# The update stage of a graph network: node tables in blocks of five tiles, a new order of the vector products, and outer products shared between ScalarE and VectorE

## The diff under test

The message tables are loaded, added and copied in five blocks of five tiles, the first ahead of the weights, each later one while the tiles of the block before run; VectorE does the additions of a block inside the tile loop, in the third tile of the block before. The loop over tiles is unrolled by five. The product's columns and the scaled weights are laid out with the summed index innermost, so GpSimd's fold and VectorE's sum read runs of 32 contiguous elements. Of the 64x64 outer products VectorE makes the first 32 rows in one instruction; ScalarE makes the other 32 as 32 scaled copies of 64 columns, eight after each of its first four quad copies. GpSimd no longer adds its two products; VectorE adds both to its own.

```diff
+        raw_Y = part(YW)
+        zbuf = [raw_Y[0:P], part(YW)[0:P]]
+        NJ, NBLOCK = 5, NT // 5
+        tab5 = [part(NJ * D)[0:P].rearrange("p (j c) -> p j c", j=NJ) for _ in range(T)]
...
         def tiles(eng, body):
-            body(Group(0, 0, 1))
-            with eng.Fori(0, NT - 1) as i:
-                body(Group(i, 1, 1))
+            for u in range(NJ):
+                body(Group(0, u, NJ, NT))
+            with eng.Fori(0, NBLOCK - 2) as i:
+                for u in range(NJ):
+                    body(Group(i, NJ + u, NJ, NT))
+            for u in range(NJ):
+                body(Group(0, NT - NJ + u, NJ, NT))
...
             def _(sp):
-                for k in range(T):
-                    sp.dma_start(tab5[k], aggs[k][0:N, :].rearrange("(p j) c -> p j c", p=P)).then_inc(aggs_loaded, 16)
+                def load(c):
+                    wait(sp, cats_made, c.back(1))
+                    for k in range(T):
+                        rows_v = aggs[k][0:N, :].rearrange("(p j) c -> p j c", p=P)
+                        sp.dma_start(tab5[k], rows_v[:, bass.ds(c.number(NJ), NJ), :]).then_inc(aggs_loaded.sem, 16)
+                load(Group(0, 0, 1, NBLOCK))
...
+                for c in range(1, NBLOCK):
+                    load(Group(0, c, 1, NBLOCK))
...
             def _(pool):
-                    wait(pool, q_rest, j, 1)
-                    nc.gpsimd.tensor_tensor(q_part[0], q_part[0], q_part[1], ALU.add).then_inc(q_rest.sem, 1)
                     for k in range(3):
-                        zk = zbuf[k % 2]
+                        zk = zbuf[k % 2].rearrange("p (w s) -> p w s", s=2 * CV)
                         wait(pool, z_made, j, k)
-                        nc.gpsimd.tensor_tensor(zk[:, 0:YW // 2], zk[:, 0:YW // 2], zk[:, YW // 2:YW],
+                        nc.gpsimd.tensor_tensor(zk[:, :, 0:CV], zk[:, :, 0:CV], zk[:, :, CV:2 * CV],
                                                 ALU.add).then_inc(z_halved.sem, 1)
...
             def _(dve):
+                def take_block(c):
+                    wait(dve, aggs_loaded, c)
+                    agg = tab5[0]
+                    for k in range(1, T):
+                        if k > 1:
+                            wait(dve, aggs_added, c, k - 2)
+                        o = agg if k < T - 1 else tab5[T - 1]
+                        nc.vector.tensor_tensor(o, agg, tab5[k], ALU.add).then_inc(aggs_added.sem, 1)
...
-                def q000(j, half):
+                def q000(j):
                     n = CS // 2
-                    if half == 0:
-                        wait(dve, q_turned, j.back(1))
+                    wait(dve, q_turned, j.back(1), 3)
+                    l, r = outer_product(of(x0a0, j, slice(0, n)), of(x0a0, j, slice(CS, 2 * CS)))
+                    nc.vector.tensor_tensor(q[:, 0:n * CS].rearrange("p (u v) -> p u v", u=n), l, r, ALU.mult).then_inc(q000_made.sem, 1)
...
-                                            zbuf[k % 2][:, 0:YW // 2].rearrange("p (s w) -> p w s", w=CV).unsqueeze(1),
+                                            zbuf[k % 2].rearrange("p (w s) -> p w s", s=2 * CV)[:, :, 0:CV].unsqueeze(1),
                                             AX.X, ALU.add).then_inc(z_summed.sem, 1)
...
                 def body(j):
-                    q000(j, 0)
+                    u = j.off % NJ
+                    if u == 0:
+                        wait(dve, cats_made, block_of(j))
+                    if u == 2 and block_of(j).ahead(1).exists():
+                        take_block(block_of(j).ahead(1))
+                    q000(j)
...
-                    q000(j, 1)
-                    wait(dve, q110_made, j.back(1))
+                    wait(dve, q_turned, j.back(1))
...
-                    wait(dve, q_rest, j)
-                    nc.vector.tensor_tensor(q[:, Q0:Q0 + Q1], q[:, Q0:Q0 + Q1], q_part[0], ALU.add).then_inc(q110_made.sem, 1)
+                    for k in range(2):
+                        if k:
+                            wait(dve, q110_made, j, 0)
+                        else:
+                            wait(dve, q_started, j)
+                        wait(dve, q_rest, j, k)
+                        nc.vector.tensor_tensor(q[:, Q0:Q0 + Q1], q[:, Q0:Q0 + Q1], q_part[k], ALU.add).then_inc(q110_made.sem, 1)
...
             def _(act):
+                def scaled_rows(j, k):
+                    wait(act, q_turned, j.back(1), k)
+                    for u in range(8 * k, 8 * k + 8):
+                        nc.scalar.activation(q[:, CS * u:CS * (u + 1)], cat_tile[:, CS:2 * CS], ACT.Copy,
+                                             scale=cat_tile[:, u:u + 1]).then_inc(rows_made.sem, 1)
                 def body(j):
                     take(j)
+                    wait(act, tile_taken, j, 0)
                     for k in range(QUADS):
...
                         keep(qT[k % 3], ps[:, 4 + k % 2, 0:W], q_kept)
+                        if k < 4:
+                            scaled_rows(j, 4 + k)
...
                 def turn_quad(j, k):
-                    if k in (0, 4):
-                        wait(pe, q000_made, j, k // 4)
+                    if k == 0:
+                        wait(pe, q000_made, j)
+                    elif 4 <= k < 8:
+                        wait(pe, rows_made, j, 8 * (k - 4) + 7)
```

More of the change, by code:

```diff
@@ L1879, in build @@
         qT = [part(W) for _ in range(3)]
-        tabs_at = cut["at"]
         q = part(Q0 + Q1)[0:P]
         q_part = [part(Q1)[0:P] for _ in range(2)]
[L1883 to L1886, removed]
+        raw_Y = part(YW)
+        zbuf = [raw_Y[0:P], part(YW)[0:P]]
+        NJ, NBLOCK = 5, NT // 5
+        tab5 = [part(NJ * D)[0:P].rearrange("p (j c) -> p j c", j=NJ) for _ in range(T)]
+        cleared5, scaled5, aggs_loaded = sem("cleared5"), sem("scaled5"), event("aggs_loaded", 16 * T)
         weights5_loaded = Count(sem("weights5_loaded"), 16)
-        dve5, x_copied, both_made, cats_made = sem("dve5"), sem("x_copied"), sem("both_made"), sem("cats_made")
-        tile_taken = event("tile_taken", 2)
+        dve5, x_copied, both_made = sem("dve5"), sem("x_copied"), sem("both_made")
+        aggs_added, cats_made, x1_copied = event("aggs_added", T - 1), event("cats_made", 4), sem("x1_copied")
+        tile_taken, rows_made = event("tile_taken", 2), event("rows_made", CS // 2)
         cat_turned, cat_kept, y_made = event("cat_turned", 2), event("cat_kept", 2), event("y_made")
-        q000_made, q_started, q_rest, q110_made = event("q000_made", 2), event("q_started"), event("q_rest", 3), event("q110_made")
+        q000_made, q_started, q_rest, q110_made = event("q000_made"), event("q_started"), event("q_rest", 2), event("q110_made", 2)
         q_turned, q_kept, q_used = event("q_turned", QUADS), event("q_kept", QUADS), event("q_used", QUADS)
@@ L1897, in tiles, with block_of @@
         def tiles(eng, body):
-            body(Group(0, 0, 1))
-            with eng.Fori(0, NT - 1) as i:
-                body(Group(i, 1, 1))
+            for u in range(NJ):
[5 more added lines that the diff above has]
+                body(Group(0, NT - NJ + u, NJ, NT))
+        def block_of(j):
+            return Group(j.i, j.off // NJ, 1, NBLOCK)
         def of(array, j, *at):
@@ L1914, in _ @@
             def _(sp):
-                for k in range(T):
-                    sp.dma_start(tab5[k], aggs[k][0:N, :].rearrange("(p j) c -> p j c", p=P)).then_inc(aggs_loaded, 16)
-                sp.wait_ge(cleared5, 1)
+                def load(c):
[4 more added lines that the diff above has]
+                load(Group(0, 0, 1, NBLOCK))
+                sp.wait_ge(cleared5, 2)
                 ld = lambda a, b: weights5_loaded(sp.dma_start(a, b, allow_slow_non_contiguous=True))
@@ L1923, in _ @@
                         ld(wQ[k * v:(k + 1) * v, at * CS:(at + n) * CS].rearrange("p (c w) -> p c w", c=n), us[k])
-                ld(wY[0:CS, 0:YW // 2], w["wu011"].rearrange("u v w -> u (v w)"))
-                ld(wY[CS:2 * CS, YW // 2:YW].rearrange("p (u w) -> p u w", u=CV), w["wu101"].rearrange("u v w -> v u w"))
+                ld(raw_Y[0:CS, 0:YW // 2], w["wu011"].rearrange("u v w -> u (v w)"))
+                ld(raw_Y[CS:2 * CS, YW // 2:YW].rearrange("p (u w) -> p u w", u=CV), w["wu101"].rearrange("u v w -> v u w"))
                 ld(wLA[0:CS, 0:CS], w["lu0"])
@@ L1934, in _ @@
             def _(pool):
+                nc.gpsimd.memset(raw_Y, 0.0).then_inc(cleared5, 1)
                 nc.gpsimd.memset(room[:, w5_at:w5_end], 0.0).then_inc(cleared5, 1)
-                pool.wait_ge(cats_made, 7)
+                pool.wait_ge(x_copied, 1 + 3)
+                pool.wait_ge(scaled5, 5)
                 def body(j):
+                    if j.off % NJ == 0:
+                        wait(pool, cats_made, block_of(j))
                     for k in (1, 2):
@@ L1959, in _ @@
                 dv = Count(dve5)
[L1960 to L1967, removed]
+                def take_block(c):
```

(54 more changed lines are left out.)

## The computation

```python
agg = jax.ops.segment_sum(msgs, row, num_segments=N)
a0, a1 = _split(agg)
x0, x1 = _split(node_features)
out0 = (einsum('eu,ev,uvw->ew', x0, a0, wu000)
        + INV_SQRT3 * einsum('euk,evk,uvw->ew', x1, a1, wu110)) / sqrt(fan0)
out1 = (einsum('eu,evk,uvw->ewk', x0, a1, wu011)
        + einsum('euk,ev,uvw->ewk', x1, a0, wu101)) / sqrt(fan1)
d0, d1 = _lin(x0, x1, lu0, lu1)
return node_features + _merge(out0 + d0, out1 + d1)
```

## Baseline

| what | value |
|---|---|
| median time of 3 runs | 4777.38 us |
| the profiled execution's own time | 4779.15 us |
| its span | 4777.4 us |
| whole span, busy: PE / DVE / ACT / POOL | 3722.4 / 3048.2 / 2062.7 / 2513.7 us |
| the stretch 4250 to 4750 us of the last stage, busy: PE / DVE / ACT / POOL | 416.34 / 496.69 / 166.01 / 430.86 us |
| granted TensorE clock in that stretch (mean) | 0.91 |

### Its profile

How to read it: one execution, slowest core, us unless ns; L and a number is a source line. 1 busy time by engine, 2 the same in 40 slices (tenths; PEclk the granted TensorE clock), 3 DMA queues, 4 the chain that set the end, 5 groups by cost and what they waited for, 6 DMA issues and landing times. The chain is left out here.

```text
span 4777.4 us, 84160 instructions
## 1 busy us (share of the span) xinstructions
PE 3722.4 (78%) x18810; PEld 2267.0 (47%) x18810; DVE 3048.2 (64%) x7700; ACT 2062.7 (43%) x7619; POOL 2513.7 (53%) x1973
## 2 busy tenths in 40 slices
PE   2687775999999999999999982356878877178886
PEld 2466663444444444454444441234555555145554
DVE  9066663666656666665666650402988888299998
ACT  0244443555455455545555540112666666233332
POOL 0077776444444444434444412122888888378886
PEclk9999999899989999989999985556999999689988
DMA  2211111122222222222222212014999999400000
GB/s 65 75 21 21 21 21 38 43 54 54 53 54 55 52 53 54 57 49 52 55 54 53 54 34 83 26 34 107 203 199 194 201 198 196 102 9 0 0 0 17
DMA packets 403929, 323.64 MB, mean 68 GB/s; under 512 B 183715, under 2 KB 333682, under 8 KB 402431
## 3 DMA queue, kind: packets, MB, share of 16 engines
q1 hardware_dynamic: 282929, 204.55, 15.2%
q0 software_dynamic: 120752, 116.79, 13.8%
HBM read 215.37 MB, written 105.72 MB: 67 GB/s over the span
## 5 line engine op out<-in xcount | busy, mean ns | idle before, releaser
L948 POOL DMA_INDIRECT room<-src_rows,room x416 | 405.3, 974 | 988.8 <-DMA room<-in_order 713.8
L1157 ACT ACTIVATE room<-ps 128x164 f32<-128x164 f32 (+7 forms) x1105 | 431.0, 409 | 883.0 <-PE ps L1367 423.9
L1665 POOL DMA_INDIRECT aggs<-room x416 | 658.5, 1583 | 159.0 <-issue 72.9
L1002 DVE TENSOR_TENSOR room<-ps,room 128x512 f32<-128x512 f32 x520 | 328.9, 682 | 354.3 <-PE ps L1274 354.3
L948 POOL DMA_INDIRECT room<-dst_rows,room x416 | 462.3, 1111 | 140.4 <-issue 140.4
L991 DVE SCALAR_TENSOR_TENSOR room<-ps,room 128x128 f32<-128x128 f32 (+1 forms) x1664 | 452.7, 335 | 111.5 <-PE ps L1291 92.0
L723 POOL DMA_INDIRECT in_order<-room x416 | 405.1, 974 | 186.4 <-issue 114.8
L1291 PE MATMUL ps<-room 96*128 96x480 f32 x832 | 387.0, 588 | 1.4 <-DVE room L991 1.4
L1207 ACT ACTIVATE room<-ps,room 128x32 f32<-128x32 f32 (+1 forms) x1664 | 330.4, 315 | 92.0 <-PE ps L1282 92.0
L2052 ACT ACTIVATE room<-ps 128x500 f32<-128x500 f32 (+1 forms) x350 | 169.7, 500 | 366.0 <-PE ps L2100 311.6
L1778 PE MATMUL ps<-room 128*128 128x352 f32 x832 | 326.3, 475 | 0.0
(11 more groups left out here) (278 smaller groups left out, 8133.2 us busy)
## 6 DMA issues: line engine op xcount, KB each, us to landing
room<-proj_rows SPq DMA_DIRECT2D x416, 272.0 KB
sums<-room SPq DMA_DIRECT2D x416, 82.0 KB
room<-in_order SPq DMA_DIRECT2D x208, 52.0 KB, 2.0
aggs<-room SPq DMA_DIRECT2D x4, 2109.4 KB
room<-aggs SPq DMA_DIRECT2D x4, 1953.1 KB
proj_rows<-room SPq DMA_DIRECT2D x1, 7171.9 KB
in_order<-room POOLq DMA_INDIRECT x416, 2.1
room<-src_rows,room POOLq DMA_INDIRECT x416
```

What stands on the lines that cost most here:

```text
L948: nc.gpsimd.indirect_dma_start(to[b][:, t * D:(t + 1) * D], None, table, bass.IndirectOffsetOnAxis(ap=e_pay[q][:, t, c:c + 1].bitcast(I32) ...
L1002: nc.vector.tensor_tensor(by_tile(prod[k]), ps[:, at:at + 2, 256 * half:256 * half + 256].rearrange("p b (i e) -> p b i e", i=2), by_tile( ...
L1157: nc.scalar.activation(out_, in_, ACT.Copy, scale=scale).then_inc(ev.sem, 1)
L1665: nc.gpsimd.indirect_dma_start(aggs[t], bass.IndirectOffsetOnAxis(ap=m_first[k.off % 4][:, t:t + 1], axis=0), m_msg[b][:, t, :], None, com ...
```

## Timing with the edit

Change in run time: +1.2%.

The changed kernel takes 4833.07 us (median of 4 runs, 4829.25 to 4836.23), the kernel before 4774.47 us (median of 4 runs, the three of the table and one more): a ratio of 1.0118, 95% interval 1.0093 to 1.0143. It is slower by 1.2%.

The account below looks back on a forecast made before the run. TensorE with ScalarE was taken to become the slowest chain of the tile loop, lengthened by ScalarE's scaled copies. The sum was 4777 + 82 (rounds) - 45 (entry), about 4814 us; predicted 4815 us, range 4760 to 4880.

Parts of the forecast that it names:

- The step that VectorE's relief can give little: Tile loop: TensorE with ScalarE needs about 20.2 us without VectorE, so relief gives at most 1.2 us a tile, some 30 us.
- The step that the copies cannot hide: ScalarE's eight copies after each of four quads delay the next quad: about 2.25 us a quad instead of 1.16.
- The counter-case: Scaled copies hide behind quads already turned: round 20.2 us, kernel about 4700 us; chance of faster 0.15.
- The term for the rounds: Tile loop: round grows from 21.4 to 24.7 us, 3.3 x 25, about 82 us more.
- The clock was named as a risk: TensorE would wait more often, and a lower granted clock could add some more time; no size given.
- The term for the entry: Before the tile loop: one fifth of the tables and the weights load in about 30 us; loop starts 45 us earlier.
- A step that only the experiments corrected: Tile loop: VectorE then has slack, and the block additions in the loop cost nothing.

## Review

### Why the prediction was right

The forecast was a slower kernel, 4815 us with a range of 4760 to 4880. The measured 4833 us (4774 before) lies in it, and the mechanism held. The main cause: ScalarE's 32 scaled copies of a tile stand between the copies of quads for which TensorE waits, and make TensorE and ScalarE the slowest chain of the tile loop. The mean round grew from 21.88 us, when VectorE was busy for 496.69 of 500 us, to 26.54 us. With the same copies moved to the 6 us in which ScalarE waits for the columns anyway, the kernel took 4740.39 us against 4833.07 us; put alone into the old kernel, between the quads, they made it 2.4% slower (4898.31 us).

**The step that VectorE's relief can give little.** It was said that TensorE and ScalarE need nearly as long for a round as VectorE, so that less work for VectorE and GpSimd is worth some 1.2 us a tile at most. In the changed kernel relief of VectorE gave nothing: with its additions set back to one and the copies left in place, the ratio to the old kernel was 1.0125 against 1.0118, and VectorE waited for the columns for 123.6 us of 500. The size of 1.2 us was read from one tile and is not tested by a run.

**The step that the copies cannot hide.** The counter-case, copies hidden behind quads already turned, did not come: TensorE turns only two quads ahead, and in one round of the changed kernel's trace it waited 1.15 us for the copy of the second quad and again for that of the third.

**The term for the rounds was too small.** 82 us were forecast, 3.3 us a round; 112 us were measured, 4.66 us a round. The round itself was forecast at 24.7 us and came to 26.54. The forecast counted its growth from 21.4 us, read in one tile, and the mean of the old rounds was 21.88, which hid a part of the miss by luck. Two sizes were off:

- A quad with its copies took 2.38 us, and not 2.25: 0.5 us a round over four quads. The eight copies took 1.91 us (4501.81 - 4499.90), 0.24 each, and not 1.7 us, and the copy of the quad itself, until the next work starts, 0.47 us (4502.28 - 4501.81) and not 0.54. The price was taken from copies of 32 columns at 0.197 us. The Trainium skill, "ScalarE: Activation LUTs", section "What ACT_TABLE_LOAD costs", gives 186 ns plus 0.833 ns a column, 93 ns more for an operand that is a pointer, and an overlap of 93 ns back to back; an estimate from it is 239 ns for these copies, and the trace agrees.
- The clock was named as a risk and not priced. In the changed kernel it was 0.52 for about 10 us of that round and 0.80 over 500 us, 0.91 before. With TensorE's waits filled by matmuls that nobody reads it was 0.96, the mean round 24.53 us and the kernel 50 us faster (4782.95 us). So the clock costs about 2.0 us a round, the larger miss, and with it restored the round comes close to the 24.7 us of the forecast. Some of these 2.0 us are no loss of the change, since the old kernel ran at 0.91 and not at 0.96; how much is not shown.

**The term for the entry was a little small, the other way.** 45 us were forecast; from the first work of the stage to the first tile it is 53 us less (86.5 to 33.5 us). The blocks do what was expected. The traces of both kernels give the shares: the wait for loads ends after 26.5 us instead of 64.2, 37.7 us less; the additions and copies, 17.1 us behind the load before, now end before the weights have landed; the scaling of the weights takes 6.4 us instead of 4.7. Loading was forecast at about 30 us.

**A step that only the experiments corrected.** It was said that VectorE would have slack and that the block additions in the loop would cost nothing. Both hold in the changed kernel, where VectorE is busy for 390.88 of 500 us, but only because the other two engines became slower. Without the copies VectorE sets the round at 24.85 us, 3 us more than in the old kernel, and the kernel takes 4792.67 us, no faster than the old one. The main cause is the addition moved from GpSimd: the two additions take 4.67 us in a round, the one took 1.4 us, and with the addition given back too the mean round fell to 21.74 us. With the copies and the addition both given back and only blocks, unrolled loop and layout left, the kernel took 4717.54 us, 1.3% faster than before (ratio 0.9871). So the part of the change that helps is the entry. The layout shortens VectorE's sums from 1.930 to 1.208 us each, 2.2 us a round; groups by line, the kernel before and the changed one:

```profile
L2000 DVE TENSOR_REDUCE room<-room 125x1024 f32 x68 | 131.3, 1930 | 0.0
...
L2022 DVE TENSOR_REDUCE room<-room 125x1024 f32 x45 | 54.4, 1208 | 0.0
```

Little of that is left in the mean round of 21.74 us, because four of the 24 rounds carry a block's additions and take 27.6 us on average, against 20.56 us for the others. Where VectorE sets the round, the block additions are not free.

### What to carry to other kernels

Work handed to an idle engine costs most where that engine's next instruction is the one another engine waits for: look where in its order the idle time lies and how long it is, and put the work there. Here 7.76 us of copies went into 6 us of idle time, which made the kernel 93 us faster than with the copies between the quads, but the fastest kernel of all (4717.54 us) moved neither the copies nor the addition. Before an engine is relieved, price the chain that comes second; here one tile put it within 1.2 us of the first, and the moves turned it into the first. The waits put into TensorE's stream cost twice here, by themselves and by the lower clock behind them, so the granted clock belongs in the sum.

### What the runs showed of the hardware

VectorE's instructions with two inputs in SBUF and GpSimd's instructions did not run side by side. Timeline of the kernel without ScalarE's copies, and last a line of the changed kernel, from a tile in which GpSimd idled:

```profile
4484.41 2.93 DVE L2040 TENSOR_TENSOR room<-room 125x1024 f32 x1
...
4482.30 3.96 POOL L1964 TENSOR_TENSOR room<-room 125x1024 f32 x1
...
4491.66 4.77 DVE L2050 TENSOR_TENSOR room<-room 125x1024 f32<-125x1024 f32 x2
...
4489.62 5.73 POOL L1969 TENSOR_TENSOR room<-room 125x1024 f32<-125x1024 f32 x2 [3.36 <-DVE room L2016]
...
4471.42 1.22 DVE L2038 TENSOR_TENSOR room<-room 125x1024 f32 x1
```

GpSimd's product ends at 4486.26, and VectorE's, which stands as started at 4484.41, ends 1.08 us later, at 4487.34; with GpSimd idle the same instruction took 1.22 us in all. VectorE's two additions end at 4496.43, again 1.08 us behind GpSimd's second fold (4495.35): the first took 1.46 us, and the second, behind the fold, about 3.3 of the 4.7 us that both took. The sums, with one input, took 1.20 to 1.22 us in all 75 cases, whatever GpSimd did. The Trainium skill, "SBUF — State Buffer", section "Who interferes with whom", says that a VectorE instruction with two SBUF inputs contends with a GpSimd instruction that reads SBUF, and that one with at most one such input does not, outside its two-port modes; the trace agrees. Moving the addition from GpSimd to VectorE did not free VectorE from GpSimd: its price was 3.2 us a round and not the 1.4 us of the addition that VectorE already had.

In one round of the changed kernel the granted clock went from 1.00 (4498 to 4504 us) to 0.52 (4504 to 4514 us) after two waits of TensorE of 1.15 us each, and no longer one. With six small matmuls in each of three such waits of a tile it was 0.96 over 450 us, against 0.80 over 500 us without them.
